# Global attention by pairs of heads in a fused attention and local-attention kernel

**Profile.** One profiled execution on the slowest core, in us unless ns is written; L12 is line 12 of the kernel. 1 busy time (PEld: TensorE's weight loads), 2 busy tenths in 40 slices (PEclk: granted clock), 3 DMA queues, 4 the chain that ended last, 5 costly groups with the idle time before them and its releaser, 6 DMA issues.

```text
span 1665.2 us, 40333 instructions
## 1 busy us (share of the span) xinstructions
PE 1445.4 (87%) x15536; PEld 1146.6 (69%) x15536; DVE 1136.9 (68%) x2380; ACT 1132.6 (68%) x2301; POOL 1134.9 (68%) x1096
## 2 busy tenths in 40 slices
PE   4899898989898899987788889995978999999786
PEld 4677777767676777766577677774756777777565
DVE  2676666757666666775678778884747888888556
ACT  2787676767676676865466666674946777777577
POOL 1555656565655666564789888883757888888667
PEclk9999999999999999998899989997988999999888
DMA  6567575656567565755235344432003444444401
GB/s 161 101 122 121 103 127 100 124 105 118 111 113 127 96 127 99 140 103 104 42 64 112 72 79 78 78 75 51 14 1 62 75 76 79 78 80 83 76 14 51
DMA packets 502138, 147.56 MB, mean 89 GB/s; under 512 B 481554, under 2 KB 493372, under 8 KB 501948
## 3 DMA queue, kind: packets, MB, share of 16 engines
q1 hardware_dynamic: 498858, 144.20, 47.4%
q10 hardware_dynamic: 3090, 0.78, 0.2%
HBM read 8.40 MB, written 2.10 MB: 6 GB/s over the span
## 4 chain that ended last, share of the span: by engine, by line
POOL 37%; PE 28%; DMA 10%; ACT 9%; issue 8%; DVE 7%; SPq 1%; POOLq 0%; ACTq 0%; DVEq 0%
POOL parts L476 9%; PE bank L304 6%; DMA pt<-parts 6%; PE bank L306 5%; POOL lparts L523 5%; PE bank L305 5%; POOL work L541 5%; POOL work L559 3%; ACT parts L662 3%; DMA lpt<-lparts 3%; POOL work L529 2%; PE bank L1489 2%; POOL xh L461 2%; POOL rstd L456 1%; POOL xf L461 1%
## 5 line engine op out<-in xcount | busy, mean ns | idle before, releaser
L476 POOL TENSOR_TENSOR parts<-prob,parts 128x1280 f16<-128x1280 f32 x128 | 336.6, 2630 | 306.4 <-ACT parts L662 306.4
L685 ACT ACTIVATE prob<-bank,negmax 128x128 f32<-128x128 f32 (+3 forms) x512 | 254.1, 528 | 123.0 <-DVE negmax L981 75.5
L981 DVE TENSOR_REDUCE negmax<-bank 128x1 f32<-128x128 f32 (+3 forms) x512 | 234.9, 485 | 41.4 <-PE bank L1379 36.5
L662 ACT ACTIVATE mid<-bank 128x512 fp32r<-128x512 f32 x256 | 151.7, 597 | 129.6 <-PE bank L1537 78.9
L304 PE MATMUL bank<-xt_hi,mid 128*128 128x128 f32 (+3 forms) x512 | 199.7, 390 | 38.9 <-ACT prob L685 38.5
L976 DVE TENSOR_TENSOR mid<-bank,mid 128x512 fp32r<-128x512 f32 x256 | 176.1, 691 | 71.6 <-ACT mid L662 69.9
L1489 PEld LDWEIGHTS bank<-big 64*128 64x128 f32 x3072 | 178.7, 190 | 27.6 <-issue 27.6
L1489 PE MATMUL bank<-big 64*128 64x128 f32 x3072 | 187.8, 276 | 0.0
L662 ACT ACTIVATE parts<-prob 128x1280 f16<-128x1280 f32 x128 | 161.9, 1265 | 19.9 <-DMA pt<-parts 19.8
L305 PE MATMUL bank<-xt_lo,mid 128*128 128x128 f32 (+3 forms) x512 | 167.7, 328 | 0.0
L306 PE MATMUL bank<-xt_hi,mid 128*128 128x128 f32 (+3 forms) x512 | 167.3, 327 | 0.0
(11 more groups left out here) (210 smaller groups left out, 4090.9 us busy)
## 6 DMA issues: line engine op xcount, KB each, us to landing
vsh<-lva SPq DMA_DIRECT2D x112, 130.0 KB, 2.4
pt<-parts SPq DMA_TRANSPOSE x128, 4.9
lpt<-lparts SPq DMA_TRANSPOSE x128, 3.0
out<-xf SPq DMA_DIRECT2D x8, 256.0 KB, 2.3
stage<-in_L_ffn_wqkv SPq DMA_DIRECT2D x2, 768.0 KB
hs<-xf SPq DMA_DIRECT2D x10, 127.0 KB
hs<-xf ACTq DMA_DIRECT2D x6, 127.0 KB
stage<-in_L_ffn_w SPq DMA_DIRECT2D x2, 341.0 KB
```

Of the source, the lines that this page charges most:

```text
L476: pool.tensor_tensor(parts[n][:, SCORES:], prob[n][:, :], parts[n][:, 0:SCORES], ALU.subtract).then_inc(p_lo, 1)
L662: return act.activation(dst, src, ACT.Copy)
L685: act.activation(prob[g % 2][:, SO[j]:SO[j] + SW[j]], bank[n % 3][:, 0:SW[j]], ACT.Exp, bias=negmax[:, g % 2, j:j + 1]).then_inc(s_exp, 1)
L981: dve.tensor_reduce(negmax[:, g % 2, j:j + 1], bank[n % 3][:, 0:SW[j]], AX.X, ALU.max, negate=True).then_inc(s_max, 1)
```

**Starting point.**

| | before |
|---|---|
| time, median of 3 | 1674.16 us (1669.43 to 1674.46) |
| profiled execution, its own time | 1666.96 us |
| its span | 1665.2 us |
| mean granted TensorE clock | 0.953 |
| TensorE busy | 1445.4 us (87%) |
| VectorE busy | 1136.9 us (68%) |
| ScalarE busy | 1132.6 us (68%) |
| GpSimd busy | 1134.9 us (68%) |
| DMA queue 1, share of 16 engines | 47.4% |

**Computes.**

```python
q = jnp.einsum('ntc,hdc->nhtd', x, w_q)
k = jnp.einsum('ntc,hdc->nhtd', x, w_k)
v = jnp.einsum('ntc,hdc->nhtd', x, w_v)
a = jnp.einsum('nhtd,nhsd->nhts', q, k) / jnp.sqrt(dk)
a = jax.nn.softmax(jnp.where(mask, -jnp.inf, a), axis=-1)   # mask: key later than query
y = jnp.einsum('nhts,nhsd->nthd', a, v)
y = y.reshape(y.shape[0], y.shape[1], -1) @ w_o
...
x = x + _layernorm(attention(_layernorm(x)))
x = x + _layernorm(two_local_layers(_layernorm(x)))
```

**Patch.** Weights of queries and of keys are kept apart (transposed once at the start), and each product projects two heads at a time into 128 rows, 64 per head. The scores of two heads are computed with 64-row operands, one head in rows 0 to 63 and the other in rows 64 to 127 of the array, into two banks. Scores have two slots of two banks (three slots of one bank before). One reduction takes the maximum for both heads. There are four `prob` buffers instead of two, and the loop on every engine goes by pairs. The values' product uses half of `wide` for one head at a time, normalised per head; the other half takes the transposed uses that had a bank of their own.

```diff
-        mh = [big[0][:, H * C * n:H * C * (n + 1)].rearrange("p (h c) -> p h c", h=H) for n in range(2)]
+        wqk = [[big[0][:, H * DK * (2 * a + n):H * DK * (2 * a + n + 1)] for n in range(2)] for a in range(2)]
...
+            prob += [sa(f"prob{n}", [P, SCORES]) for n in (2, 3)]
...
-            def a_exp(g, j):
-                n = NT * g + j
+            def a_exp(q, j):
+                n = NT * q + j
                 act.wait_ge(s_max, n + 1)
-                if j == 0 and g >= 2:
-                    act.wait_ge(p_lo, g - 1)
-                act.activation(prob[g % 2][:, SO[j]:SO[j] + SW[j]], bank[n % 3][:, 0:SW[j]], ACT.Exp,
-                               bias=negmax[:, g % 2, j:j + 1]).then_inc(s_exp, 1)
+                if j == 0 and q >= 2:
+                    act.wait_ge(p_lo, 2 * q - 2)
+                for e in range(2):
+                    ex = act.activation(prob[(2 * q + e) % 4][:, SO[j]:SO[j] + SW[j]], bank[2 * (n % 2) + e][:, 0:SW[j]], ACT.Exp,
+                                        bias=negmax[:, q % 2, j, e:e + 1])
+                ex.then_inc(s_exp, 1)
 
             def a_high(g):
                 if g >= 2:
                     act.wait_ge(p_turned[(g - 2) % 3], 16 * ((g - 2) // 3 + 1))
...
-                copy(parts[g % 2][:, 0:SCORES], prob[g % 2][:, :]).then_inc(p_hi, 1)
+                act.wait_ge(s_exp, NT * (g // 2 + 1))
+                copy(parts[g % 2][:, 0:SCORES], prob[g % 4][:, :]).then_inc(p_hi, 1)
...
+            a_turned(("x", 0))
+            for p in ASLOTS:
+                for use in turned_v(p):
                     a_turned(use)
...
+                for q in pair_at(p, 1):
+                    a_qk(q, 0)
+                for q in pair_at(p, -1):
+                    a_high(2 * q)
+                for use in turned_x(p):
                     a_turned(use)
...
+                for q in pair_at(p, 0):
+                    a_exp(q, 1)
+                for q in pair_at(p, 1):
+                    a_qk(q, 1)
+                for q in pair_at(p, -1):
+                    a_high(2 * q + 1)
+                for use in turned_y(p):
+                    a_turned(use)
+                for use in turned_back(p):
+                    a_tail(use[1])
+                for q in pair_at(p, 0):
+                    a_exp(q, 2)
+                    a_exp(q, 3)
+                for q in pair_at(p, 1):
+                    a_exp(q, 0)
...
-            def a_max(g, j):
-                n = NT * g + j
+            def a_max(q, j):
+                n = NT * q + j
                 dve.wait_ge(s_ps, n + 1)
-                dve.tensor_reduce(negmax[:, g % 2, j:j + 1], bank[n % 3][:, 0:SW[j]], AX.X, ALU.max,
-                                  negate=True).then_inc(s_max, 1)
...
+                two = quad[:, 1024 * (n % 2):1024 * (n % 2) + 1024].rearrange("p (e n) -> p e n", e=2)
+                dve.tensor_reduce(negmax[:, q % 2, j, :], two[:, :, 0:SW[j]], AX.X, ALU.max, negate=True).then_inc(s_max, 1)
...
-            def a_scores(g, j):
-                n = NT * g + j
-                if n >= 3:
-                    pe.wait_ge(s_exp, n - 2)
+            def a_qk(q, a):
+                n = 2 * q + a
+                if n:
+                    pe.wait_ge(z_lo, n)
+                if q % PAIRS == 0:
+                    pe.wait_ge(t_done, TURN[("x", q // PAIRS)] + 1)
+                w0 = P * (q % PAIRS)
+                three(pe, bank[5], cut(wqk[a], lambda t: t[:, w0:w0 + P]),
+                      cut(xta[q // PAIRS % 2], lambda t: t[:, :])).then_inc(z_ps, 1)
+
+            def a_scores(q, j):
+
+                n = NT * q + j
+                if n >= 2:
+                    pe.wait_ge(s_exp, n - 1)
                 if j == 0:
-                    pe.wait_ge(z_lo, g + 1)
-                acc = bank[n % 3]
-                z = cut(zt, lambda t: t[:, g % 2, P * j:P * j + P])
-                three(pe, acc[:, 0:SW[j]], z, cut(xta[g // H % 2], lambda t: t[:, 0:SW[j]]), stop=False)
-                pe.matmul(acc[:, SW[j] - P:SW[j]], ident16[:, :], causal[:, :], start=False, stop=True).then_inc(s_ps, 1)
+                    pe.wait_ge(z_lo, 2 * q + 2)
+                acc = [bank[2 * (n % 2) + e] for e in range(2)]
+                for first, second in ((0, 0), (0, 1), (1, 0)):
+                    for e in range(2):
+                        rows = slice(DK * e, DK * e + DK)
+                        pe.matmul(acc[e][:, 0:SW[j]], qkt[q % 2][0][first][rows, P * j:P * j + P],
+                                  qkt[q % 2][1][second][rows, 0:SW[j]], start=first == second, stop=False)
+                for e in range(2):
+                    mm = pe.matmul(acc[e][:, SW[j] - P:SW[j]], ident16[:, :], causal[:, :], start=False, stop=True)
+                mm.then_inc(s_ps, 1)
...
+                for q in pair_at(p, 0):
+                    a_scores(q, 1)
+                for q in pair_at(p, -4):
+                    a_out(q)
...
+                for q in pair_at(p, -2):
+                    a_pv(2 * q)
+                for use in turned_x(p):
                     a_turned(use)
+                for q in pair_at(p, 0):
+                    a_scores(q, 2)
+                for q in pair_at(p, 1):
+                    a_qk(q, 1)
+                for use in turned_y(p):
+                    a_turned(use)
+                for q in pair_at(p, 0):
+                    a_scores(q, 3)
+                for q in pair_at(p, 2):
+                    a_qk(q, 0)
+                for use in turned_back(p):
+                    a_turned(use)
+                for q in pair_at(p, -2):
+                    a_pv(2 * q + 1)
+                for q in pair_at(p, 1):
+                    a_scores(q, 0)
```

More of the change, by code:

```diff
@@ L56, with pair_at, turned_v, turned_x @@
 VROW = DK + 1
[L59 to L85, removed]
+ASLOTS = range(-2, PAIRS_A + 5)
+def pair_at(p, k):
+    return [p + k] if 0 <= p + k < PAIRS_A else []
+def turned_v(p):
+    b, k = divmod(p + 2, PAIRS)
+    return [("v", b, 2 * (k % NT) + k // NT)] if 0 <= b < BATCH else []
+def turned_x(p):
+    b, s = divmod(p, PAIRS)
+    return [("x", b + 1)] if s == 1 and 0 <= b < BATCH - 1 else []
+def turned_y(p):
+    return [("y", q) for q in pair_at(p, -3)]
+def turned_back(p):
+    b, s = divmod(p, PAIRS)
+    return [("back", b - 1)] if s == 3 and 1 <= b <= BATCH else []
+TURNED = [("x", 0)] + [use for p in ASLOTS for use in turned_v(p) + turned_x(p) + turned_y(p) + turned_back(p)]
 TURN = {use: n for n, use in enumerate(TURNED)}
@@ L155, in sem @@
             return ctx.enter_context(nc.semaphore(name))
-        bank = [ctx.enter_context(nc.psum_tensor(f"bank{i}", [P, 512], F32)) for i in range(6)]
+        quad = ctx.enter_context(nc.psum_tensor("quad", [P, 2048], F32))
+        bank = [quad[:, 512 * i:512 * i + 512] for i in range(4)]
+        bank += [ctx.enter_context(nc.psum_tensor(f"bank{i}", [P, 512], F32))[:, :] for i in (4, 5)]
         wide = ctx.enter_context(nc.psum_tensor("wide", [P, 1024], F32))
@@ L186, in sandwich @@
         mid = [sb(f"mid{n}", [P, 2048], F32R) for n in range(2)]
-        zt = [mid[0][:, 1024 * n:1024 * n + 1024].rearrange("p (a t) -> p a t", a=2) for n in range(2)]
-        yt = [mid[1][:, T * n:T * n + T] for n in range(2)]
+        qkt = [[[mid[r][:, T * (2 * a + n):T * (2 * a + n + 1)] for n in range(2)] for a in range(2)] for r in range(2)]
         ysb = sb("ysb", [P, 2, NT, 2, DK])
@@ L312, in sandwich @@
         block = ctx.enter_context(nc.Block())
[L315 to L316 removed]
+        raw_q = stage[:, 0:H * DK].rearrange("p (g c) -> p g c", g=PAIRS)
+        raw_k = stage[:, H * DK:2 * H * DK].rearrange("p (g c) -> p g c", g=PAIRS)
         raw_v = sq[:, :].rearrange("p (g c) -> p g c", g=PAIRS)
@@ L465, in a_first_norm, with a_low @@
                 a_root(n_step, 2 * NT * (b + 1), mv0, vare0, rstd0, n_rstd, b + 1)
+                if b:
+                    pool.wait_ge(t_ps, TURN[("x", b - 1)] + 1)
                 a_normed(lambda j: x1[:, NT * b + j, :], lambda j: xh[:, j, :], mv0, rstd0, xh_ready)
-            a_first_norm(0)
[L469 to L480, removed]
+            def a_low(g):
+                pool.wait_ge(p_hi, g + 1)
+                if g >= 2:
+                    pool.wait_ge(p_turned[(g - 2) % 3], 16 * ((g - 2) // 3 + 1))
+                pool.tensor_tensor(parts[g % 2][:, SCORES:], prob[g % 4][:, :], parts[g % 2][:, 0:SCORES],
+                                   ALU.subtract).then_inc(p_lo, 1)
+            a_first_norm(0)
+            for p in ASLOTS:
+                for q in pair_at(p, -1):
+                    a_low(2 * q)
+                    a_low(2 * q + 1)
+                b, s = divmod(p, PAIRS)
+                if s == 4 and 1 <= b < BATCH:
+                    a_root(e_step, 4 * NT * b, mv, vare, rstd, e_rstd, 2 * b)
+                    a_normed(lambda j: x1[:, NT * (b - 1) + j, :], lambda j: xf[:, NT * (b - 1) + j, :], mv, rstd, e_norm)
+                b, s = divmod(p, PAIRS)
```

(182 more changed lines are left out.)

131 lines of the change are left out of this document (39 added, 92 removed).

**Estimate beforehand.** TensorE was taken to set the attention stage's pace, helped by waits between engines. From 5.81 to 5.05 us a head, 0.76 us times 128 heads is 97 us off 1674: 1577 us, range 1530 to 1640.

**Effect.** New time over old: 0.9684, so faster.

| | before | after |
|---|---|---|
| median of 4 | 1674.31 us (1669.43 to 1675.1) | 1620.74 us (1616.33 to 1623.72) |
| ratio to before, 95% interval | | 0.9684 (0.9654 to 0.9714) |
| profiled execution, its own time | 1666.96 us | 1621.95 us |
| its span | 1665.2 us | 1620.1 us |
| mean granted TensorE clock | 0.953 | 0.93 |

The account below looks back on a forecast made before the run.

Parts of the forecast that it names:

- the two halves work together: Attention scores on TensorE: two heads' scores should take little more than one head's, from local-stage products at 0.060 us each.
- TensorE set the pace of the attention stage before: Attention stage before: TensorE in a group for 327.05 of 360 us, so it sets the pace, helped by waits between engines.
- 1.0 us a head off TensorE: Attention scores: TensorE's work falls by 1.0 us a head from about 2.2 us; not all of it reaches the end.
- the pace of 5.05 us a head: Attention stage after the change: 5.05 us expected for each head, 0.76 us less than before.
- transposition loop: Turning of the probabilities over two parts buffers: high part, low part, transposition; 4.4 us a head, about 4.75 with handovers.
- the 97 us that were forecast: Whole kernel: expected gain of 0.76 us a head times 128 heads, off 1674 us.
- The pace of before: Attention stage before: 62 heads in 360 us, read as 5.81 us a head.
- With the local stages unchanged: Stages outside attention: assumed to take the same time as before, so they add nothing to the 97 us.
- The four probability buffers: Attention stage: four buffers take away the exponential's wait on the low part; no size given.
- The way to a slower end: Attention stage: two score slots and ScalarE's in-order queue put work in series, 6.2 us a head, 1724 us; slower chance 0.12.

**Why the prediction was right, and where it was too large.**

The kernel became 53.6 us faster (1674.31 to 1620.74 us, ratio 0.9684). The gain has two causes of similar size. The larger one is that the scores of two heads are computed in the two halves of TensorE's array at the same time; the other is that there are four probability buffers instead of two. With the products of both heads put into one half, and all else of the change kept, a head took 5.55 us from the ninth to the last head, where it took 5.74 us before the change and 5.32 us after it: of 50.0 us won there, 26.8 us go with the halves and 23.2 us do not. The four buffers alone, put into the kernel before, brought it from about 1669 to 1641.95 us, 24 to 27 us, of which 18.8 us lie in the same stretch. What kept the gain from being larger is in the main the transposition of the probabilities: with half as much to transpose the changed kernel took 1549.31 us.

- **That the two halves work together** was right. The four steps of a pair's scores, up to their masks, take 2.66 us for two heads; with both heads in one half they take 4.55 us, the widest of them 1.59 us instead of 0.90, and TensorE is busy 350.43 of 360 us. Putting one head's three products before the other's in the program changes nothing (0.90 us, 1621.09 us). The Trainium skill, TensorEngine Tiling (Array Packing), Key Properties, says that tiles operate independently, so that weight loads and products of different tiles can run in parallel; the trace agrees with it, at 1.59 / 0.90 = 1.77 times for this step rather than the full two times that its section Theoretical Speedup gives as the upper limit.
- **That TensorE set the pace of the attention stage before** was right only in part. Without any work taken off TensorE, four probability buffers and a third buffer for the parts brought the kernel before from 1668.15 to 1625.21 us. So the waits between engines, which the prediction named only as a help, held the pace as well.
- **The term "1.0 us a head off TensorE" was too large.** A head's scores went from 2.12 us to 1.33 us, about 0.8 us. Of these 0.8 us only part reaches the end: from the ninth head on the halves are worth 5.55 - 5.32 = 0.23 us a head.
- **The step that was most mis-sized is the pace of 5.05 us a head.** It was set above a floor by the transposition loop of (1.265 + 2.629 + 4.9) / 2 = 4.4 us a head, 4.75 with the handovers, as if this loop were never waited for. The measured pace is 5.29; 0.24 us over 128 heads is 31 of the 97 us that were forecast. The 4.9 us is the median time from issue to landing before; after the change the median is 5.3, and in the chain of work that ended last, from 354 to 381 us, a transposition takes 6.56 and 6.19 us: high copy to high copy is 10.57 us for two heads there, 5.28 us a head. The loop closes like this part of the time: in 300 to 660 us 27 of 68 high copies waited for a transposition, 26.7 us in all. Two runs show that it holds the kernel: a third buffer for the parts brought the changed kernel from 1620.74 to 1584.59 us, and transposing only the high half brought it to 1549.31 us. The long landings were there before the change too, up to 6.6 us; why some take 6 us or more and others 4.8 is not shown.
- **The pace of before was read too high.** The stretch of 62 heads in 360 us gave 5.81 us a head; the whole stage, first to last low part, has 5.73. Over 128 heads this alone is 10 us of the 97 us that were forecast. In the profiles the stage's pace wins (5.73 - 5.29) times 127 = 55 us.
- **"With the local stages unchanged" and an unchanged start** hid two small losses: the first head's low part comes 6.2 us later (51.48 instead of 45.30 us), and the rest after the last one takes 4.0 us longer. By the ninth head the start has been made up to 0.9 us (90.45 against 89.52 us).
- **The four probability buffers** were mentioned as a wait taken away, without a price. This was the term left at nothing: put alone into the kernel before they bring it to 1641.95 us, about half of the gain. Without what they bring the time would have been some 1640 us or more (an estimate: 1620.74 us and the 18.8 to 23.2 us from above), at or beyond the end of the range of 1530 to 1640 us; that the time lies well inside it is in part luck. From the ninth head on the two causes add up to the gain: 23.2 us are there without the halves, mostly from the buffers, and 26.8 us come with the halves. The time of the whole kernel hides this, because with both heads in one half it is at 1673.41 us, no faster than before: there TensorE ran at a granted clock of 0.53 between 40 and 100 us (0.92 in the changed kernel), and the ninth head came 24.1 us later. What the merged maximum and the two slots of score banks cost or bring by themselves was not tried.
- **The way to a slower end**, with scores, maximum and exponential in series over two slots, did not come about: the exponential's waits fell in 300 to 660 us, for the maximum from 38.3 us to 12.8 us and for the low part from 25.1 us to 9.6 us.

The waits after, in 300 to 660 us, show the new order of things (who waited for whom: us, times, longest us):

```profile
PEld wide L309 <- DMA pt<-parts: 37.3, 24, 3.9
PE wide L309 <- DMA pt<-parts: 27.4, 19, 3.5
ACT parts L673 <- DMA pt<-parts: 26.7, 27, 1.8
PEld quad L1409 <- ACT prob L697: 12.7, 31, 1.7
ACT prob L697 <- POOL parts L479: 9.6, 9, 2.6
```

Before the change TensorE's largest wait for another engine was for the exponential (23.3 us on its weight loads); now it is for the transposition (37.3 us).

**What to carry to other kernels.**

When an engine that sets the pace gets faster, go around the loop of the buffers behind it with the longer times that a transfer takes, and not only with the median of the slower kernel: here the median was 4.9 us and became 5.3 us, landings of 6.2 to 6.6 us stood in the chain, and a third buffer was worth 36 us. Two products that contract over 64 rows belong in the two halves of the array (here the widest step took 0.90 us instead of 1.59), and their order in the program did not matter here. Before a change is credited with its gain, put its buffers alone into the kernel before: here they carried 24 to 27 us by themselves, and with a third buffer for the parts the kernel before came to 1625.21 us, almost the 1620.74 us of the whole change. And when a run takes one thing out of a change, read its pace stage by stage before its time is called the price: here 24 of some 52 us had been lost before the ninth of 128 heads.

**What was unexpected in the hardware.**

Products written as three for one half and then three for the other still ran side by side: the step of 512 columns took 0.90 us to its masks in either order.

The start became slower although it has less work. TensorE's share in the first stretches, before the change (columns: stretch, length, busy us and count of TensorE, its weight loads, VectorE, ScalarE, GpSimd, granted clock, DMA share, GB/s):

```profile
10.00:20.00 10.00, 8.84 (x40) 8.22 (x40) 3.98 (x6) 5.38 (x10) 0.00 (x0) 1.00 1.10 292
20.00:30.00 10.00, 1.46 (x5) 1.06 (x6) 2.78 (x11) 0.60 (x1) 5.66 (x10) 1.00 0.71 195
```

and after:

```profile
10.00:20.00 10.00, 2.40 (x13) 1.80 (x11) 5.89 (x14) 5.12 (x9) 1.16 (x4) 0.76 1.08 285
20.00:30.00 10.00, 3.67 (x10) 2.54 (x10) 1.09 (x5) 1.20 (x2) 4.49 (x7) 0.50 0.53 158
30.00:40.00 10.00, 6.44 (x20) 3.81 (x20) 4.02 (x13) 1.84 (x4) 4.40 (x6) 0.67 0.04 7
```

With the weights only transposed instead of multiplied, TensorE is busy 2.40 us instead of 8.84 us between 10 and 20 us, and after that its granted clock is 0.50 between 20 and 30 us, the lower of its two levels (1.2 GHz), where the kernel before kept 1.00 (2.4 GHz). How much of the 6.2 us later start is due to the clock and how much to the new order of the first slots was not tried. With both heads' scores in one half, the same start went on at the lower level: the granted clock was 0.53 between 40 and 100 us with TensorE busy 58.52 of 60 us, and 1.00 between 100 and 660 us. Why it rose so late is not shown.
